# One column score per step issued ahead of the products with V in a fused attention and FFN kernel

### Which function is being tuned?

```python
scores = jnp.einsum('bhqd,bhkd->bhqk', q, k) / np.sqrt(HEAD_DIM)   # HEAD_DIM = 16, 1024 keys
attn = jax.nn.softmax(scores, axis=-1)
out = jnp.einsum('bhqk,bhkd->bhqd', attn, v)
```

### Which lines change?

The first column score of each step (j = 0) is issued one step sooner: in step s TensorE now makes the scores 1, 2 and 3 of step s+1 and then score 0 of step s+2, in front of the products with V of step s. One more score is issued ahead of the loop. `HEAD_AT` is dealt anew so that neighbours in the new order still lie in the same sequence of array halves. The turn in the ring of banks of the maxima's transposition moves by one head with it, and ScalarE's copy of the maxima stands behind the first exponential of step CHAIN + 1 = 6 instead of the last one of step 5.

```diff
-HEAD_AT = (1, 3, 0, 2)
+HEAD_AT = (0, 1, 3, 2)
@@ key_turn, max_turn
-            return n + U + 1 + (1 if s > CHAIN and U < UNITS - 1 else 0)
+            return n + U + 1 + (1 if (s, j) > (CHAIN + 1, 0) and U < UNITS - 1 else 0)
-            return key_turn(U - 1, CHAIN, REP - 1) + 1 if U else 0
+            return key_turn(U - 1, CHAIN + 1, 0) + 1 if U else 0
@@ ScalarE, attend
-                        if s == CHAIN and j == REP - 1 and not last:
+                        if s == CHAIN + 1 and j == 0 and not last:
                             maxima(U + 1, 1 - par)
@@ TensorE, attend
                     def cols(j):
-                        if s + 1 < TT:
-                            score_cols(U, s + 1, j)
+                        at = s + 2 if j == 0 else s + 1
+                        if at < TT:
+                            score_cols(U, at, j)
                         elif not last:
-                            score_cols(U + 1, 0, j)
+                            score_cols(U + 1, at - TT, j)
...
-                    cols(0)
+                    cols(1)
                     rows(0, 0)
                     rows(0, 1)
-                    cols(1)
                     cols(2)
+                    cols(3)
                     rows(1, 0)
-                    cols(3)
+                    cols(0)
                     rows(1, 1)
                     weigh(U, par, s, first)
@@ TensorE, ahead of the first unit
             for j in range(REP):
                 score_cols(0, 0, j)
+            score_cols(0, 1, 0)
```

### Where does the old version spend its time?

One profiled execution on the slowest core, in us unless ns is written; L12 is line 12 of the kernel. 1 busy time (PEld: TensorE's weight loads), 2 busy tenths in 40 slices (PEclk: granted clock), 3 DMA queues, 4 the chain that ended last, 5 costly groups with the idle time before them and its releaser, 6 DMA issues.

```text
span 796.7 us, 10351 instructions
## 1 busy us (share of the span) xinstructions
PE 694.1 (87%) x3658; PEld 412.8 (52%) x3658; DVE 613.9 (77%) x855; ACT 393.9 (49%) x751; POOL 168.9 (21%) x158
## 2 busy tenths in 40 slices
PE   3889999999999907999999999999999998777876
PEld 2767777878788803333333333333333333456654
DVE  6898877158767617689899999999999851889973
ACT  2432323022321313078888888888888887422221
POOL 3442321122301130022020202020110000333542
PEclk9999999999999965589999999999999999876879
DMA  8513425022000594001000000000000000000001
GB/s 301 135 53 93 114 85 132 1 66 67 1 0 5 62 121 153 21 7 22 20 22 21 21 22 21 21 21 22 21 21 22 2 2 1 0 1 0 9 34 64
DMA packets 19062, 36.04 MB, mean 45 GB/s; under 512 B 4264, under 2 KB 5544, under 8 KB 18504
## 3 DMA queue, kind: packets, MB, share of 16 engines
q1 hardware_dynamic: 19016, 35.43, 18.3%
HBM read 23.39 MB, written 2.10 MB: 32 GB/s over the span
## 4 chain that ended last, share of the span: by engine, by line
PE 51%; DVE 23%; ACT 11%; issue 7%; DMA 4%; POOL 3%; SPq 1%; POOLq 0%; DVEq 0%
PE PS L1272 15%; PE PS L1259 14%; ACT sb_PR L695 8%; PE PS L1111 4%; PE PS L1112 4%; PE PS L1113 4%; DVE sb_MX L965 3%; DMA sb_QS<-sb_QP 3%; PE PS L1241 3%; DVE sb_W2F L841 2%; DVE sb_XN L787 2%; PE PS L1297 2%; PE PS L1298 2%; DVE sb_XE L1046 1%; DVE sb_N L832 1%
## 5 line engine op out<-in xcount | busy, mean ns | idle before, releaser
L965 DVE TENSOR_REDUCE sb_MX<-PS 128x1 f32<-128x1024 f32 x256 | 301.2, 1220 | 54.2 <-PE PS L1241 54.2
L695 ACT ACTIVATE sb_PR<-PS 128x512 f32<-128x512 f32 x512 | 266.1, 603 | 57.2 <-PE PS L1259 56.4
L1241 PE MATMUL PS<-sb_KS,sb_QS 48*128 48x512 f32 x512 | 204.3, 487 | 24.1 <-DMA sb_QS<-sb_QP 20.3
L1259 PE MATMUL PS<-sb_QS,sb_KS 50*128 50x512 f32 x512 | 186.2, 450 | 19.5 <-ACT sb_PR L695 9.8
L1259 PEld LDWEIGHTS PS<-sb_QS,sb_KS 50*128 50x128 f32 x512 | 84.0, 186 | 161.6 <-ACT sb_PR L695 138.4
L1272 PE MATMUL PS<-sb_PR,sb_VS 128*32 128x512 f32 x1024 | 137.1, 607 | 1.2
L1241 PEld LDWEIGHTS PS<-sb_KS,sb_QS 48*128 48x128 f32 x512 | 87.7, 196 | 47.1 <-issue 21.9
L1111 PE MATMUL PS<-sb_XNH,sb_WH 128*128 128x512 f32 x176 | 70.2, 399 | 8.1 <-POOL sb_WL L423 5.6
L1113 PE MATMUL PS<-sb_XNH,sb_WL 128*128 128x512 f32 x176 | 69.2, 393 | 0.0
L1112 PE MATMUL PS<-sb_XNL,sb_WH 128*128 128x512 f32 x176 | 69.1, 392 | 0.0
L485 POOL COPY sb_VS<-sb_V 128x128 f32 (+1 forms) x16 | 4.7, 293 | 188.8 <-PE PS L1272 188.5
(11 more groups left out here) (185 smaller groups left out, 1016.9 us busy)
## 6 DMA issues: line engine op xcount, KB each, us to landing
sb_QS<-sb_QP SPq DMA_DIRECT2D x96, 64.0 KB, 2.2
sb_P<-in_p SPq DMA_DIRECT2D x22, 256.0 KB, 2.8
sb_S<-in_s SPq DMA_DIRECT2D x22, 256.0 KB, 4.0
sb_KS<-sb_KP SPq DMA_DIRECT2D x12, 256.0 KB, 12.4
sb_S<-in_s SPq DMA_DIRECT2D x44, 64.0 KB, 2.5
sb_X<-in_x SPq DMA_DIRECT2D x4, 512.0 KB, 9.0
out<-sb_ZO SPq DMA_DIRECT2D x8, 256.0 KB, 2.0
sb_RAW<-in_wqkv SPq DMA_DIRECT2D x6, 256.0 KB, 3.7
```

Source lines behind the costliest of these rows:

```text
L695: act.activation(PR[:, s % 2, j], PS[:, key_bank(key_turn(U, s, j))], ACT.Exp, scale=float(HD) ** -0.5).then_inc(sem("exp_done"), 1)
L965: dve.tensor_reduce(MX[:, par, i % LANES, i // LANES:i // LANES + 1], PS[:, b:b + 2], mybir.AxisListType.XY, ALU.max).then_inc(sem("max_do ...
L1241: ins = pe.matmul(PS[:, b + c], QS[at:at + SROWS, slot, j, P * qt:P * qt + P], KS[at:at + SROWS, g, DIM * c:DIM * c + DIM], start=True, st ...
L1259: pe.matmul(PS[:, key_bank(turn)], KS[at:at + MROWS, U & (KVH - 1), P * s:P * s + P], QS[at:at + MROWS, U & (RING - 1), HEAD_AT[j] // LANE ...
```

### How long did it take before?

| what | value |
|---|---|
| time, median of 3 runs | 797.65 us (794.29 to 798.56) |
| profiled execution | 798.47 us, span 796.7 us |
| busy over the span | PE 694.1, DVE 613.9, ACT 393.9, POOL 168.9 us |
| busy in 500 to 580 us (attention) | PE 75.78, DVE 73.73, ACT 66.16 of 80 us, granted TensorE clock 1.00 |
| exponentials (L695) | 512, 603 ns each, 57.2 us idle before them, 56.4 of it behind the column scores (L1259) |
| products with V (L1272) | 1024 instructions, four at a time, 607 ns each |
| row maxima (L965) | 256, 1220 ns each, 54.2 us idle before them, behind the row scores (L1241) |

### Faster or slower?

New time over old: 1.0331, so slower.

The changed kernel takes 824.75 us (median of 4 runs, 818.32 to 826.58) against 798.05 us before: a ratio of 1.0331, 95% interval 1.0283 to 1.038. The range given was 802 to 822 us; the direction was right, the size was about half.

The account below looks back on a forecast made before the run. A loop between TensorE and ScalarE, no engine alone, was taken to set the 2.60 us attention step. Longer steps (7 us) and the output copy (6 us) add 13 us: 811 us predicted, range 802 to 822.

Parts of the forecast that it names:

- The score ahead is worth nothing: TensorE-ScalarE loop: with three banks the early score waits for the second exponential, so the loop keeps its 2.60 us.
- The prediction's way to the other side: Products release ScalarE early, the waiting score evens out unit ends: 793 us; chance of faster 0.05.
- The new wait lengthens each step: First exponential waits for the products reading its buffer: step 2.66 us, 0.06 more, about 120 steps, 7 us.
- the sum: Attention step from the products' start: 1.06, 0.04, 0.49, 0.60, 0.05 and 0.42, making 2.66 us.
- the release of ScalarE by the products: Products' start to first exponential: 1.06 us for the products and 0.04 to start.
- The copy of the output in the loop: Once per unit, the copy between first and second exponential comes inside the loop: about 0.4 us more, 15 times, 6 us.

### Why the direction was right and the size was half

**The main cause.** The change made the kernel slower because the first exponential of each step now waits until the products with V have read the buffer that it overwrites. With a third buffer for those exponentials, and the rest of the change kept, the kernel took 798.59 us against 798.6 before (ratio 0.9999, 0.9976 to 1.0023), and the steady step fell from 2.76 back to 2.61 us. It takes the copy's share back too: the step with the copy and the one ahead of it took 6.02 us together in the changed kernel and 5.39 with the third buffer, against 5.36 before. There the first exponential has run before the products end, and the copy stands 0.5 us ahead of the second exponential.

**The score ahead is worth nothing: right.** The prediction said that with three banks the early score must wait for the second exponential, so that the loop of exponential, score, products, score moves by one head and keeps its 2.60 us. With the buffer's wait away, the changed order ran at 2.61 us a step. The loop, not the order within it, set the time. The prediction's way to the other side, products that release ScalarE early and a waiting score that evens out the ends of the units (793 us), did not come: the release was late, as told next, and with the buffer's wait away the kernel took 798.59 us.

**The new wait lengthens each step: right in kind, too small.** The forecast was 2.66 us a step, 0.06 more; measured were 2.76, 0.16 more. The step of the sum that failed is the release of ScalarE by the products: 1.06 us for them and 0.04 to start, together 1.10. Measured: 1.20. The rest of the sum held (0.49 to the second exponential, 0.60 for that, 0.05, 0.43 for the score's place: 2.77). The 0.04 had been read where a single score ended and its exponential began, and that is not the price of this wait; it has two more parts:

- The products' end in the trace is modelled, and they release 0.06 us behind it. The trace before had a row for this that was not used: at the end of the attention, a copy that waits for the last products alone.

```profile
683.88 0.16 PEld L1272 LDWEIGHTS PS<-sb_PR,sb_VS 128*32 128x32 f32 x8 [0.89 <-ACT sb_PR L695]
...
685.01 0.60 ACT L717 ACTIVATE sb_OT<-PS 128x512 f32<-128x512 f32 x1 [1.19 <-PE PS L1272]
```

  From the start of those products' weights to the copy it is 1.13 us (683.88 to 685.01), 0.03 more than the 1.10 of the sum. With the third buffer the copy of the output waits for the products alone as well, and starts 1.13 us after their start (532.12 to 533.25).
- The exponential waits for two things, its score and the products. With the wait for the score left out (the products imply it) the start fell from 1.20 to 1.13 us behind the products, the step from 2.76 to 2.70, and the kernel took 815.91 us (813.25 to 823.48). In the kernel before, the score came last and the second wait cost nothing that the rows show: an exponential with two waits started 0.53 us after its score began, and so did one with a single wait in the changed kernel (680.39 to 680.92, behind the transposes of unit 14):

```profile
680.39 0.73 PE L1259 MATMUL PS<-sb_QS,sb_KS 50*128 50x512 f32 x3
...
680.92 1.58 ACT L695 ACTIVATE sb_PR<-PS 128x512 f32<-128x512 f32 x3 [0.76 <-PE PS L1259]
```

  After the change the products come last, and it costs 0.07. The wait for the products is also the second of the two in the program; whether the cost goes with that order or with the products was not tried.

In the 14 units between the first and the last the forecast comes to 12.3 us (112 steps x 0.06 and 14 copies x 0.4) and the trace shows 21.0. The missed 0.10 us is worth 11.2 there, and the copy's part was 0.8 us smaller than forecast: 22.7. Of the rest, 1.0 us is only counted elsewhere: the delay by transposes behind unit 14 (L1285) falls into that unit before the change and into the last unit after it. The steps about the copy of the maxima gave some 0.7 back.

The Trainium skill bears on both points, in its page "Perfetto Trace Analysis". The section "Tensor Engine Instruction (MATMUL, LD_WEIGHTS)" says that a matmul's end is computed from its size and a delay for SBUF, and that the semaphore is pushed only when PSUM has acknowledged the data; this case's traces agree, with 1.13 us to the release against a modelled 1.06 to 1.07. The section "Identifying Dependency Chains" says that an instruction which waits on several engines may get a separate semaphore instruction ahead of it. Here both waits are for TensorE, so the sentence need not cover them, and no run here shows such an instruction; why the second wait costs 0.07 us stays open.

**The copy of the output in the loop: right.** Forecast were about 0.4 us more in that step, 15 times, 6 us. The step grew from 2.76 to 3.25 us, and 0.16 of that is the loop's own lengthening, so the copy's part is 0.34 us, 5 us in all. With the copy moved behind the second exponential the step fell to 2.91 us, which is worth 5.3 us, and the kernel to 816.26 us; some 2.5 us more of that fall goes with the clock in the last unit.

**What stays open.** The sum had no term for the clock. In the last unit the granted clock fell to 0.50 in the profile of the changed kernel (688 to 692 us), and two steps there took 9.53 us together against 6.67 before, and 7.00 with the copy moved, at a clock of 1.00. With the 1.0 us that is counted there, 0.50 for the step with the copy and 0.16 for each of the three other steps, that makes up the 4.8 us that the last unit lost. In the first unit, which lost 2.2 us, one step took 3.87 us against 2.61; the clock stood at 0.50 and 0.83 there (340 to 348 us), and at 1.00 in the kernel before from 344 us. The profiles with the copy moved, with the wait for the score left out, and with the third buffer hold 1.00 from 660 us to the last step of the attention. Of the four runs of the changed kernel the shortest (818.32 us) has the highest mean granted clock, 0.938, and the others have 0.928 to 0.932. Whether the change causes the fall was not tried.

### What carries over to other kernels?

When an instruction is moved ahead in a loop between two engines, count the buffers on both sides: a score issued early needs a free bank to be written and its exponential a free buffer to write to, and here the buffer, not the bank, came to set the step. Take the price of a release from a row with the same releaser and the same number of waits, not from another pair of instructions: 0.1 us in a loop of 128 turns was nearly half of the loss here. What a copy on the engine that closes the loop costs goes by which side of the released instruction it stands on: here 0.49 us each time inside the loop, and 0.14 to 0.15 beside it.

### What did the runs show of the hardware?

A second wait on an instruction is not always free; here it cost time when the products were the last to come (and the second in the program's order of waits), and none that shows when the score was. The same exponential started 1.20 us after the products began with two waits, and 1.13 with one. While the score came last, in the kernel before, the exponential with two waits started 0.04 us after the score's modelled end, as one with a single wait did in the changed kernel.
